# Graph convolution: vertex degrees from block sums by VectorE and GpSimd and one-column matmuls, with the record counts made behind the scaled rows

## The diff under test

The degrees are summed in two halves of four target blocks. VectorE adds six of the eight source blocks, GpSimd adds the other two, both into memory that the scaled rows take later. TensorE then sums over the partitions with one-column matmuls, two for each of the eight node blocks, which put every degree on its own partition. VectorE's counting of records comes after the eight scaled row blocks, and the two prefix matmuls go between the first and the second of TensorE's eight sums.

```diff
-        degree = sb("degree", [P, NB])
-        junk = sb("junk_gcn", [P, 2, P])
-        deg_b = psum(c, "deg_b", [P, N], stack)
+        degree = psum(c, "degree", [P, NB], stack)
+        near_sum, far_sum = (hs[:, n:n + 2, :].rearrange("p a (b i) -> p (a b) i", i=P) for n in (0, 2))
...
 tensor:
-                for half in range(2):
-                    for b in range(NB):
-                        last = nc.tensor.matmul(deg_b[:, half * D:half * D + D], c.ones[:],
-                                                adjacency(c, b, half * FB, FB), start=(b == 0),
-                                                stop=(b == NB - 1))
+                for b in range(NB):
+                    if b % FB == 0:
+                        pe.wait_ge(near_summed, (b // FB + 1) * (BY_VECTOR - 1))
+                        pe.wait_ge(far_summed, (b // FB + 1) * (NB - BY_VECTOR - 1))
+                    nc.tensor.matmul(degree[:, b:b + 1], near_sum[:, b, :], c.ones[:, 0:1], start=True, stop=False)
+                    last = nc.tensor.matmul(degree[:, b:b + 1], far_sum[:, b, :], c.ones[:, 0:1], start=False, stop=True)
                 last.then_inc(deg_ready, 1)
-                pe.wait_ge(totals_ready, 1)
-                nc.tensor.matmul(ps[3][:, 0:NB], c.before[:], totals[:], start=True, stop=True)
-                nc.tensor.matmul(ps[3][:, NB:2 * NB], c.ones[:], totals[:], start=True, stop=True) \
-                    .then_inc(sums_ready, 1)
...
                             u = half * FB + f
+                            if l == 0 and u == 1:
+                                pe.wait_ge(totals_ready, 1)
+                                nc.tensor.matmul(ps[3][:, 0:NB], c.before[:], totals[:], start=True, stop=True)
+                                nc.tensor.matmul(ps[3][:, NB:2 * NB], c.ones[:], totals[:], start=True, stop=True) \
+                                    .then_inc(sums_ready, 1)
...
 gpsimd:
+                for half in range(2):
+                    nc.gpsimd.tensor_tensor(far_sum[:, half * FB:half * FB + FB, :], adjacency(c, NB - 2, half * FB, FB),
+                                            adjacency(c, NB - 1, half * FB, FB), ALU.add).then_inc(far_summed, 1)
...
 vector (BY_VECTOR = 6):
+                for half in range(2):
+                    to = near_sum[:, half * FB:half * FB + FB, :]
+                    nc.vector.tensor_tensor(to, adjacency(c, 0, half * FB, FB), adjacency(c, 1, half * FB, FB), ALU.add) \
+                        .then_inc(near_summed, 1)
+                    for k in range(2, BY_VECTOR):
+                        dve.wait_ge(near_summed, half * (BY_VECTOR - 1) + k - 1)
+                        nc.vector.tensor_tensor(to, to, adjacency(c, k, half * FB, FB), ALU.add) \
+                            .then_inc(near_summed, 1)
+                dve.wait_ge(deg_ready, 1)
+                # (root and scaled rows as before, moved here, ahead of the counting)
...
-                dve.wait_ge(deg_ready, 1)
-                for b in range(NB):
-                    nc.vector.tensor_tensor_reduce(out=junk[:, b % 2, :], in0=deg_b[:, b * P:b * P + P],
-                                                   in1=c.ident[:], scale=1.0, scalar=0.0, op0=ALU.mult, op1=ALU.add,
-                                                   accum_out=degree[:, b:b + 1]).then_inc(degrees_turned, 1)
-                    if b:
-                        dve.wait_ge(degrees_turned, b)
-                dve.wait_ge(degrees_turned, NB)
```

More of the change, by code:

```diff
@@ L696, in gcn @@
     layers = LAYERS
+    BY_VECTOR = 6
     deg_ready, safe_ready, root_ready, scaled, agg_ready, agg_out, out_ready, step, out_free = (
@@ L699, in gcn @@
                                   "gcn_sums_out", "gcn_out_ready", "gcn_step", "gcn_out_free"))
-    degrees_turned = semaphore(c, "degrees_turned")
+    near_summed, far_summed = semaphore(c, "degrees_by_vector"), semaphore(c, "degrees_by_pool")
     again, totals_ready, sums_ready, counts_out, supers_known, places_known = (semaphore(c, n) for n in (
@@ L859, in _ @@
                 known, _, _ = chained(dve, again)
+                for half in range(2):
[7 more added lines that the diff above has]
+                dve.wait_ge(deg_ready, 1)
+                chain(nc.vector.tensor_scalar(there[:], degree[:], 0.0, None, ALU.is_gt))
+                chain(nc.vector.tensor_scalar(root_p[:], degree[:], 1e-30, None, ALU.max))
+                nc.vector.reciprocal(root_p[:], root_p[:]).then_inc(safe_ready, 1)
+                dve.wait_ge(root_ready, 1)
+                chain(nc.vector.tensor_tensor(root_p[:], root_p[:], there[:], ALU.mult))
+                for b in range(NB):
+                    nc.vector.tensor_scalar(hs[:, b, :], c.x[:, b, :], root_p[:, b:b + 1], None, ALU.mult) \
+                        .then_inc(scaled, 1)
                 known(nc.vector.memset(one[:], 1.0))
```

## The program it belongs to

```python
A = jnp.zeros((N, N)).at[edge_index[0], edge_index[1]].add(edge_weights)   # 17408 edges, N = 1024
deg = jnp.sum(A, axis=1)
dinv = jnp.where(deg > 0, deg ** (-0.5), 0.0)
A_norm = dinv[:, None] * A * dinv[None, :]
h = x
for l in range(2):
    h = A_norm @ h
    h = h @ W_gcn[l] + b_gcn[l]
    h = leaky_relu(h @ W_mlp[l] + b_mlp[l], 0.01)
x = layernorm(x + h)
```

## The kernel as it stood

| what | us |
| --- | --- |
| median of three runs | 1429.69 |
| the profiled execution's own time | 1424.42 |
| its span | 1422.6 |
| TensorE busy in the span | 1292.7 (91%) |
| VectorE busy in the span | 1061.4 (75%) |
| mean granted TensorE clock, of full speed | 0.958 |
| GpSimd, one 128x512 float32 add elsewhere in the kernel (line 1051) | 2.124 |
| counting records: line 862, eight comparisons | 1.2 |
| counting records: line 865, eight scans | 2.8 |
| counting records: line 868, the copy of the totals | 0.17 |

### Its profile

How to read it: one execution, slowest core, us unless ns; L and a number is a source line. 1 busy time by engine, 2 the same in 40 slices (tenths; PEclk the granted TensorE clock), 3 DMA queues, 4 the chain that set the end, 5 groups by cost and what they waited for, 6 DMA issues and landing times. The chain is left out here.

```text
span 1422.6 us, 21598 instructions
## 1 busy us (share of the span) xinstructions
PE 1292.7 (91%) x6407; PEld 761.0 (53%) x6417; DVE 1061.4 (75%) x1932; ACT 747.2 (53%) x1946; POOL 777.9 (55%) x808
## 2 busy tenths in 40 slices
PE   4878899899997989999695999999999999985998
PEld 2444677444444559999662444444444444452443
DVE  8987788582107379999633999999999999974033
ACT  1334455100000369898553888888888888850100
POOL 0484899167750023620155888888888888810000
PEclk9999999999998889999896999999999999997999
DMA  8725970200000300050026445444444545301001
GB/s 244 80 66 140 62 25 2 53 11 16 17 12 0 119 6 7 10 88 1 8 79 208 157 145 158 149 153 154 151 156 144 159 144 165 109 1 67 0 18 42
DMA packets 101907, 118.24 MB, mean 83 GB/s; under 512 B 51738, under 2 KB 84186, under 8 KB 101794
## 3 DMA queue, kind: packets, MB, share of 16 engines
q1 hardware_dynamic: 83905, 45.24, 17.4%
q0 software_dynamic: 17888, 71.60, 16.0%
HBM read 96.23 MB, written 11.80 MB: 76 GB/s over the span
## 5 line engine op out<-in xcount | busy, mean ns | idle before, releaser
L688 POOL DMA_INDIRECT records<-recs,place_i x136 | 139.4, 1025 | 130.5 <-POOLq L936 55.2
L1536 POOL DMA_INDIRECT far<-far_rows,far_node x150 | 167.3, 1115 | 45.4 <-issue 25.3
L1682 ACT ACTIVATE far<-far,recs 128x128 f32<-128x128 f32 x450 | 138.6, 387 | 0.0
L1112 PE MATMUL sum_ps<-wx,early_weights 128*128 128x65 f32 x1024 | 124.5, 276 | 0.0
L1112 PEld LDWEIGHTS sum_ps<-wx,early_weights 128*128 128x128 f32 x1024 | 121.4, 195 | 0.6
L500 POOL TENSOR_SCALAR hot_i<-iota_row,il 128x128 f32<-128x128 bf16 x125 | 108.0, 881 | 21.8 <-DVE il L520 19.5
L810 PE MATMUL gcn_ps<-pair,hs 128*128 128x512 f32 x256 | 112.0, 600 | 3.2 <-DVE hs L885 3.2
L1671 ACT ACTIVATE pair<-f_ps,recs 128x256 f32<-128x256 f32 x150 | 72.2, 482 | 57.6 <-PE s_ps L1615 57.6
L1581 PE MATMUL near_ps<-near_parts,hot_t 128*128 x450 | 90.1, 339 | 13.4 <-DVE hot_t L1709 13.4
L577 PE MATMUL built_ps<-hot_i,hot_j 128*128 128x256 f32 x400 | 96.1, 384 | 1.6 <-ACT hot_i L511 1.6
L1565 POOL TENSOR_TENSOR messages<-far,pair 128x768 f32<-128x768 f32 x50 | 90.9, 1818 | 10.7 <-DVE pair L1739 10.7
(11 more groups left out here) (339 smaller groups left out, 3116.6 us busy)
## 6 DMA issues: line engine op xcount, KB each, us to landing
places<-local_rows SPq DMA_DIRECT2D x75, 64.0 KB, 3.8
pair<-zeros SPq DMA_DIRECT2D x1, 4352.0 KB, 19.2
s_all<-s_rows SPq DMA_DIRECT2D x8, 512.0 KB, 6.9
records<-empty_record SPq DMA_DIRECT2D x1, 2925.0 KB, 52.8
far<-far_rows,far_node POOLq DMA_INDIRECT x150, 4.6
recs<-in_edge_attr SPq DMA_DIRECT2D x1, 2176.0 KB, 25.4
records<-recs,place_i POOLq DMA_INDIRECT x136, 2.2
w_gcn<-in_L_gnn_W_gcn SPq DMA_DIRECT2D x2, 1024.0 KB, 8.7
```

Of the source, the lines that this page charges most:

```text
L688: c.nc.gpsimd.indirect_dma_start(c.rows[:, :], bass.IndirectOffsetOnAxis(ap=c.place_i[:, t:t + 1], axis=0), c.recs[:, t, :], None).then_in ...
L1112: last = nc.tensor.matmul(sum_ps[b % 2][:, h // 4, at:at + DH + 1], prob_t[:, n % PS, k, :], wx[:, k, h, :], start=(k == 0), stop=(k == NB ...
L1536: nc.gpsimd.indirect_dma_start(far[:, u % UNROLL, k, :], None, c.far[:, :], bass.IndirectOffsetOnAxis(ap=far_node[:, t:t + 1], axis=0)) \
L1682: last = nc.scalar.activation(far[:, r, k, m * MUL:(m + 1) * MUL], far[:, r, k, (4 + m) * MUL:(5 + m) * MUL], ACT.Copy, scale=c.recs[:, u ...
```

## Timing with the edit

About level: a run takes 0.27% less time than it did.

The changed kernel took 1422.67 us (median of 20 runs, 1418.66 to 1428.4) against 1426.61 us for the kernel before, timed beside it (20 runs, 1421.04 to 1430.64): a ratio of 0.9973, 95% interval 0.9960 to 0.9985, so about 3.9 us faster. The kernel before was itself 3.1 us faster here than in the three runs that the prediction knew (1429.69 us). The profiled execution of the changed kernel took 1419.79 us.

What follows compares the result with a forecast made beforehand. The way from degrees to the first scaled row was taken to bound the stage: 10.5 us for 17.0, 6.4 gained, less prefix matmuls and clock losses, net about 4 us. Expected 1425.5 us, range 1423.0 to 1428.5.

Steps and rivals of the forecast that it cites:

- The starting time of 1429.69 us: Time of the kernel before, from the three runs that the prediction knew; the forecast for the changed kernel was 1425.5 us.
- The path that bounds the stage: Graph-convolution start: degrees to first scaled row, 17.0 us, sets the stage's end, as TensorE is busy without a break afterwards.
- Ten adds at 0.69 us, with GpSimd's done beside them at no cost: Degree sums: VectorE's ten 128x512 adds take 7.2 us with gaps; GpSimd's two, 2.12 us each, are done earlier.
- The last one-column matmuls at 2.2 us, with up to 2.2 us more at half clock: Last eight one-column matmuls before the scaled rows: sixteen passes, about 2.2 us; half clock may add up to 2.2 us.
- The net gain of about 4 us: Whole change: 6.4 us gained to the first scaled row, less prefix matmuls and lower TensorE clock, leaves about 4 us.
- Prefix matmuls 0.5 us: Prefix matmuls, formerly overlapped with VectorE, now cost TensorE about 0.5 us inside its busy stretch.
- low start of the large sums 0.3 to 1 us: After TensorE's rest the large matmuls start at a low clock, 0.3 to 1 us worse than before.
- The slow case: Clock stays at half over the first two large sums, each 6.9 us more: about 1436 us; chance of slower 0.06.
- The later stages taken as unmoved: Behind the changed stage start: no gain or loss counted for later stages; the record scatter was said to have slack.

## Afterwards

### Why the prediction was near in the difference and wrong in its sum

**Main cause.** The changed kernel was 3.9 us faster (ratio 0.9973, 0.9960 to 0.9985), from two sources. The changed stage is 2.25 us shorter (186.0 us against 188.2 in two profiles each, from ScalarE's table load to its last square root), because the first scaled row comes 13.9 us after the stage's first work in place of 17.0. The other 1.7 us, uncertain by some 1.8, lie outside the stage. There the profiles show untouched later stages that are 4.3 us shorter (964.4 us against 968.7, again twice each): TensorE has the full clock sooner after later pauses (granted 0.92 against 0.69 in the same 10 us window of the second graph layer, 0.80 against 0.50 in one of the third). This goes with where TensorE's clock rises in the changed stage and not with the changed code. Two idle matmuls in the old kernel, 1.1 us of work, alone gave it the same 964.4 us; 2.6 us of idle work in the changed kernel brought back 968.0. The profiled executions do not stand for all: over all executions, the kernels whose profiles have the short later stages gained 1.7 to 3.9 us outside the stage, not 4.3.

**The starting time of 1429.69 us: too high by 3.1 us, and this put the time outside the range.** The forecast took its 4.2 us off the median of three executions. Over 20 executions the kernel before took 1426.61 us, from 1421.04 to 1430.64, so the three lay near the upper end; its profiled execution, known beforehand, had taken 1424.42 us. The range reached down to 1423.0 us, which holds that gain only from a start of 1427.2 us or more. With the right start the same gain would have given 1422.4 us; 1422.67 was measured. But that the gain came out near, 3.9 us for 4.2, is in part luck, as the next steps show.

**The path that bounds the stage: right.** The forecast took the way from the degrees to the scaled rows as critical and TensorE as busy from there on. (Its parts make a gain of 6.5 us to the first scaled row where it says 6.4.) With VectorE's counting of records put ahead of the new sums, the first scaled row came after 18.2 us and the stage grew to 189.4; with the counting behind the scaled rows and the old degrees the stage was 188.7.

**Ten adds at 0.69 us, with GpSimd's done beside them at no cost: wrong by 2 us.** VectorE's adds took 9.2 us, not 7.2: the first two took 1.80 and 1.63 us. With GpSimd's two adds left out, all ten took 0.69 us and the first scaled row came 2.05 us sooner. GpSimd's first add began 0.01 us ahead of VectorE's and ran from 264.66 to 265.92 us; VectorE's first add ended at 266.47 us, 0.55 us later, as if it had stood still until then. The Trainium skill's page "SBUF — State Buffer", section "Who interferes with whom", says that a VectorE instruction with two inputs in SBUF contends with a GpSimd instruction that reads SBUF, over ports that are an exclusive lock, and that the order of issue decides which of the two is blocked; the trace agrees (1.80 us beside GpSimd's 1.26 us add, 0.69 without it). GpSimd's adds themselves were cheaper than the 2.12 us that the forecast took: 1.26 and 1.71 us.

**The last one-column matmuls at 2.2 us, with up to 2.2 us more at half clock: the risk was seen, and 1.4 us of it came.** They took 3.6 us at a granted clock of 0.50. The row that the 2.2 us were read from has 1.8 us of busy time for its sixteen passes, at full clock. That the clock is the reason is shown by a kernel with idle matmuls ahead of them: sixteen passes took 1.81 us at clock 1.00 and the next sixteen 3.43 us at 0.50 (274.70 to 278.13 us of its timeline). The net gain of about 4 us has room for 0.9 to 1.6 us of this, so the term is about right. The Trainium skill's page "TensorE: Matmul & The Clock Gate", section "What's actually happening", gives two levels, 1.2 and 2.4 GHz, with the low one as the default that activity lifts; the ratio of 3.43 to 1.81, 1.9, fits that.

**Prefix matmuls 0.5 us, low start of the large sums 0.3 to 1 us: right.** They cost 0.44 us and 0.4 us. The slow case, half clock over two of the large sums, did not come: the clock was back at full 4.8 us after the first scaled row began, within the first sum.

**The later stages taken as unmoved: wrong, and this hid the error in the adds.** The stage gained 3.1 - 0.4 - 0.4, or 2.25 us, where about 4 were forecast, and the 2 us of waiting beside GpSimd are the difference. From outside the stage came 1.7 us over all executions (4.3 us in the profiled ones), about what the stage lacked. So a difference near the forecast one confirms little of the sum.

### What to carry to other kernels

Before sharing elementwise work between VectorE and GpSimd, look whether both read two SBUF operands at the same time: here two adds given to GpSimd cost VectorE 2.0 us of waiting, on the path, while sparing it four adds of 0.69 us. They also doubled the one-column matmuls. An estimate from the measured parts: all fourteen adds on VectorE at 0.72 us from one to the next, eight last passes in place of sixteen (1.7 us at half clock) and 1.1 us to the first scaled row make 13.0 us in place of 13.9; no run tried it. Price short matmuls after a pause at the half clock that the windows show, not at the rate of the same form in a busy stretch. Take the time before from as many executions as the time after: three of them lay 3.1 us above the median of twenty. And when a change shifts TensorE's work by a microsecond, compare the untouched stages too, in two profiles each, before the whole difference is credited to the change.

### What the runs showed of the hardware that was not expected

- The length of untouched later stages goes with the place of the clock's rise far ahead of them. Where TensorE's granted clock came up from 0.50 to 1.00 167.0 to 167.2 us ahead of the last square root of the changed stage, the later stages took 964.2 to 964.4 us in five profiles; where it came up 166.0 to 166.4 us ahead, 968.2 to 968.7 us in four, and where it came up 169.9 us ahead, 968.0 us in one. In the profiles, adding 1.1 us of useless matmuls made the later stages 4.3 us shorter. Why one place is better than another stays open.
- Starting sooner did not raise the clock sooner. With GpSimd's adds left out the large matmuls began 2 us earlier, and the clock still came up 18.75 us after the stage's first work, as in the changed kernel; the first large sum went from 9.8 to 10.8 us, so half of the 2 us was lost again.
- Idle matmuls did not hold the clock through the one-column ones: after six of 512 columns, sixteen one-column passes and one more of 512 columns, it stood at 0.50 for the next 3.4 us although TensorE was busy for 3.30 of them.
- VectorE's eight comparisons with one tensor operand took 3.27 us beside GpSimd's adds and 1.21 us without them.
